# The first product of a graph network's edge network, with its two-row factors as three bfloat16 parts of eighteen rows

### Which function is being tuned?

```python
tw = edge_time[:, None] @ ta_w1 + ta_b1
tw = jax.nn.relu(layer_norm(tw, ta_ln_w, ta_ln_b))
tw = jnp.clip(jnp.tanh(tw @ ta_w2 + ta_b2), -3.0, 3.0)
...
e = (ea @ W_edge).reshape(-1, HEADS, C)
a_edge = (e * att_edge).sum(-1)
```

### Which lines change?

Both factors are split into three bfloat16 parts (each part is the rounding of what the parts before it left). The product of line 890 becomes one bfloat16 product with 18 rows of contraction: the six rows of edge parts, read three times, against each of the three weight parts. A set of masks from the partition number picks the weight part for each row. The edge parts are stored in memory as bfloat16, and each super-tile's load reads them with a threefold broadcast, 18 rows of 4 KB where it was 2 rows of 8 KB. The loads of the weights go to more rows, and the small loads that had semaphores of their own are counted with the others.

```diff
-    NCONST, N_E_IN, N_W_IN = 14, 26, 22
+    NCONST, N_E_IN, N_W_IN = 14, 26, 33
...
-    rate_d = dram("rate_d", (2, EP))
+    rate_d = dram("rate_d", (6, EP), BF16)
...
-                             (lhs2[0:1, :], A["L1_gnn_ta_w1"]), (lhs2[1:2, :], row_of(A["L1_gnn_ta_b1"])),
-                             (lnwb[:, :], spread(A["L1_gnn_ta_ln_w"], 2)), (taw2[:, :], A["L1_gnn_ta_w2"]),
+                             *((lhs[r:r + 3, :], A["L1_gnn_ta_w1"].to_broadcast([3, P])) for r in (0, 6, 12)),
+                             *((lhs[r:r + 3, :], spread(A["L1_gnn_ta_b1"], 3)) for r in (3, 9, 15)),
+                             (lnwb[:, :], spread(A["L1_gnn_ta_ln_w"], 18)), (taw2[:, :], A["L1_gnn_ta_w2"]),
...
-                sp.dma_start(rate_d.rearrange("a (q c) -> q a c", c=ROW), ef[:, 0:7:6, :]).then_inc(S("ef_out"), 16)
+                sp.dma_start(rate_d.rearrange("a (q c) -> q a c", c=ROW), rate16).then_inc(S("ef_out"), 16)
...
-                sp.dma_start(rateb[h], rate_d[:, ds(s * GPS * ROW, GPS * ROW)]).then_inc(S(f"rate_in{h}"), 16)
+                sp.dma_start(rateb[h], rate_d.rearrange("a (s n) -> a s n", n=GPS * ROW)[:, ds(s, 1), :].rearrange("a s n -> a (s n)").unsqueeze(0).to_broadcast([3, 6, GPS * ROW])).then_inc(S(f"rate_in{h}"), 16)
...
-            act.wait_ge(S("ta_in"), 16 * 6)
+            act.wait_ge(S("w_in"), 16 * N_W_IN)
...
-                    pe.matmul(bank(4), lhs2[:, :], rateb[h][:, gg % GPS * ROW:(gg % GPS + 1) * ROW], start=True, stop=True).then_inc(S("m1"), 1)
+                    pe.matmul(bank(4), lhs16[:, :], rateb[h][:, gg % GPS * ROW:(gg % GPS + 1) * ROW], start=True, stop=True).then_inc(S("m1"), 1)
...
-            pe.wait_ge(S("d0_in"), 16)
+            pe.wait_ge(S("w_in"), 16 * N_W_IN)
             pe.wait_ge(S("qtpad"), 1)
             pe.wait_ge(S("Wm"), 1)
+            pe.wait_ge(S("lhs"), 1)
...
+                yield
+                step(v.tensor_copy(part16[:, 0, :], lhs[:, :]))
+                step(v.tensor_tensor(lhs[:, :], lhs[:, :], part16[:, 0, :], ALU.subtract))
+                yield
+                step(v.tensor_copy(part16[:, 1, :], lhs[:, :]))
+                step(v.tensor_tensor(lhs[:, :], lhs[:, :], part16[:, 1, :], ALU.subtract))
+                yield
+                c.did(v.tensor_copy(part16[:, 2, :], lhs[:, :]))
+                c.did(v.tensor_scalar(part[:, 0:1], ipart[0:18, :], -5.5, None, ALU.is_gt))
...
+                step(v.scalar_tensor_tensor(lhs[:, :], part16[:, 1, :], part[:, 1:2], lhs[:, :], ALU.mult, ALU.add))
+                v.scalar_tensor_tensor(lhs16[:, :], part16[:, 2, :], part[:, 2:3], lhs[:, :], ALU.mult, ALU.add).then_inc(S("lhs"), 1)
...
-                    v.tensor_tensor(ef[:, 0, :], ef[:, 6, :], EW, ALU.mult).then_inc(S("ef_rows"), 1)
-            v.wait_ge(S("d0_in"), 16)
+                    c.did(v.tensor_tensor(ef[:, 0, :], ef[:, 6, :], EW, ALU.mult))
+            v.wait_ge(S("ef_sb"), 8)
+            c.wait()
+            for a in range(2):
+                r = ef[:, 6 * a, :]
+                for k in range(2):
+                    step(v.tensor_copy(rate16[:, 3 * a + k, :], r))
+                    step(v.tensor_tensor(r, r, rate16[:, 3 * a + k, :], ALU.subtract))
+                r = v.tensor_copy(rate16[:, 3 * a + 2, :], r)
...
+            v.wait_ge(S("w_in"), 16 * N_W_IN)
```

More of the change, by code:

```diff
@@ L144, in build @@
         ef = node[0:Q, 0:10 * ROW].rearrange("p (a c) -> p a c", c=ROW)
+        rate16 = node[0:Q, ROW:4 * ROW].bitcast(BF16).rearrange("p (a c) -> p a c", c=ROW)
         zero_rows = node[0:Q, 10 * ROW:11 * ROW]
@@ L153, in build @@
         aeb = ring[0:H2, free1:free1 + GPS * ROW]
-        rateb = [ring[0:2, at + 6 * ROW + i * GPS * ROW:at + 6 * ROW + (i + 1) * GPS * ROW] for i in range(2)]
+        rateb = [ring[0:18, at + 6 * ROW + i * GPS * ROW // 2:at + 6 * ROW + (i + 1) * GPS * ROW // 2].bitcast(BF16) for i in range(2)]
         assert at + 6 * ROW + 2 * GPS * ROW <= (NT + 1) * NW
@@ L234, in build @@
         taw2 = sb("taw2", [P, P])
-        lhs2 = sb("lhs2", [2, P])
-        lnwb = sb("lnwb", [2, P])
+        lhs = sb("lhs", [18, P])
+        lhs16 = sb("lhs16", [18, P], BF16)
+        part16 = sb("part16", [18, 3, P], BF16)
+        part = sb("part", [18, 3])
+        lnwb = sb("lnwb", [18, P])
         tacol = sb("tacol", [P, 2])
@@ L247, in build @@
         ticks = sb("ticks", [P, 4])
-        lhm = sb("lhm", [2, 1])
+        lhm = sb("lhm", [18, 1])
         blk = sb("blk", [Q, TPR])
@@ L319, in _ @@
             with nc.allow_non_contiguous_dma("one destination per tile"):
-                sp.dma_start(d0[0:1, :], A["dst"].unsqueeze(0)[:, 0:E:P]).then_inc(S("d0_in"), 16)
-                sp.dma_start(tacol[:, 0:1], A["L1_gnn_ta_ln_b"].unsqueeze(1)).then_inc(S("ta_in"), 16)
-                sp.dma_start(tacol[:, 1:2], A["L1_gnn_ta_b2"].unsqueeze(1)).then_inc(S("ta_in"), 16)
+                sp.dma_start(d0[0:1, :], A["dst"].unsqueeze(0)[:, 0:E:P]).then_inc(S("w_in"), 16)
+                sp.dma_start(tacol[:, 0:1], A["L1_gnn_ta_ln_b"].unsqueeze(1)).then_inc(S("w_in"), 16)
+                sp.dma_start(tacol[:, 1:2], A["L1_gnn_ta_b2"].unsqueeze(1)).then_inc(S("w_in"), 16)
                 for a in range(2):
-                    sp.dma_start(lncol[:, a:a + 1], A["L1_gnn_ip_ln_w"][a * P:(a + 1) * P].unsqueeze(1)).then_inc(S("ta_in"), 16)
-                    sp.dma_start(lncol[:, 2 + a:3 + a], A["L1_gnn_ip_ln_b"][a * P:(a + 1) * P].unsqueeze(1)).then_inc(S("ta_in"), 16)
+                    sp.dma_start(lncol[:, a:a + 1], A["L1_gnn_ip_ln_w"][a * P:(a + 1) * P].unsqueeze(1)).then_inc(S("w_in"), 16)
+                    sp.dma_start(lncol[:, 2 + a:3 + a], A["L1_gnn_ip_ln_b"][a * P:(a + 1) * P].unsqueeze(1)).then_inc(S("w_in"), 16)
             def kv_zero():
@@ L1417, in edge_moments @@
                 yield
-                step(v.tensor_reduce(lhm[:, :], lhs2[:, :], AX.X, ALU.add))
+                step(v.tensor_reduce(lhm[:, :], lhs[:, :], AX.X, ALU.add))
                 step(v.tensor_scalar(lhm[:, :], lhm[:, :], 1.0 / P, None, ALU.mult))
                 yield
-                step(v.tensor_scalar(lhs2[:, :], lhs2[:, :], lhm[:, 0:1], None, ALU.subtract))
-                step(v.tensor_tensor(lhs2[:, :], lhs2[:, :], lnwb[:, :], ALU.mult))
+                step(v.tensor_scalar(lhs[:, :], lhs[:, :], lhm[:, 0:1], None, ALU.subtract))
+                step(v.tensor_tensor(lhs[:, :], lhs[:, :], lnwb[:, :], ALU.mult))
                 yield
@@ L1433, in edge_moments @@
                 v.tensor_scalar(ef[:, 6, :], ef[:, 6, :], EPS, None, ALU.add).then_inc(S("rvar"), 1)
+                yield
[7 more added lines that the diff above has]
+                c.did(v.tensor_scalar(part[:, 0:1], ipart[0:18, :], -5.5, None, ALU.is_gt))
+                c.did(v.tensor_scalar(part[:, 1:2], ipart[0:18, :], -5.5, None, ALU.is_lt))
+                step(v.tensor_scalar(part[:, 2:3], ipart[0:18, :], -11.5, None, ALU.is_lt))
+                step(v.tensor_tensor(part[:, 1:2], part[:, 1:2], part[:, 2:3], ALU.subtract))
+                yield
+                step(v.tensor_scalar(lhs[:, :], part16[:, 0, :], part[:, 0:1], None, ALU.mult))
+                step(v.scalar_tensor_tensor(lhs[:, :], part16[:, 1, :], part[:, 1:2], lhs[:, :], ALU.mult, ALU.add))
+                v.scalar_tensor_tensor(lhs16[:, :], part16[:, 2, :], part[:, 2:3], lhs[:, :], ALU.mult, ALU.add).then_inc(S("lhs"), 1)
                 yield
@@ L1463, in _ @@
                     step(v.reciprocal(ef[:, 6, :], ef[:, 6, :]))
-                    v.tensor_tensor(ef[:, 0, :], ef[:, 6, :], EW, ALU.mult).then_inc(S("ef_rows"), 1)
-            v.wait_ge(S("d0_in"), 16)
+                    c.did(v.tensor_tensor(ef[:, 0, :], ef[:, 6, :], EW, ALU.mult))
[7 more added lines that the diff above has]
+                r = v.tensor_copy(rate16[:, 3 * a + 2, :], r)
+                if a == 0:
+                    c.did(r)
+                else:
+                    r.then_inc(S("ef_rows"), 1)
+            v.wait_ge(S("w_in"), 16 * N_W_IN)
             v.tensor_scalar(b0[:, :], d0[:, :], 7, None, ALU.arith_shift_right).then_inc(S("b0"), 1)
```

### What did one profiled run look like?

How to read it: one execution, slowest core, us unless ns; L and a number is a source line. 1 busy time by engine, 2 the same in 40 slices (tenths; PEclk the granted TensorE clock), 3 DMA queues, 4 the chain that set the end, 5 groups by cost and what they waited for, 6 DMA issues and landing times.

```text
span 2251.6 us, 34978 instructions
## 1 busy us (share of the span) xinstructions
PE 1570.2 (70%) x10204; PEld 1160.3 (52%) x10205; DVE 1461.1 (65%) x3861; ACT 731.5 (32%) x1076; POOL 1389.6 (62%) x1449
## 2 busy tenths in 40 slices
PE   5989999899994587656650688865766505888653
PEld 2644444444442586555540577764555505777642
DVE  5825555454556885548978777755589887777555
ACT  2323333333331463467750100002667601000015
POOL 1057777777773140057777777777477777777770
PEclk9989999889996698775655899987566557999875
DMA  3876555555552684035552412221155625212111
GB/s 112 357 254 174 150 151 163 148 148 161 148 152 61 211 278 145 0 99 141 136 150 65 135 53 53 53 53 24 60 162 139 145 65 165 53 52 53 52 31 29
DMA packets 153056, 269.27 MB, mean 120 GB/s; under 512 B 30211, under 2 KB 97932, under 8 KB 144325
## 3 DMA queue, kind: packets, MB, share of 16 engines
q1 hardware_dynamic: 99500, 151.23, 21.2%
q0 software_dynamic: 51744, 112.80, 18.7%
q10 hardware_dynamic: 1722, 4.07, 0.8%
HBM read 191.17 MB, written 76.81 MB: 119 GB/s over the span
## 4 chain that ended last, share of the span: by engine, by line
POOL 35%; PE 21%; issue 14%; DVE 12%; DMA 10%; ACT 7%; SPq 1%; DVEq 0%; POOLq 0%; ACTq 0%
POOL ring L570 23%; POOL ring L515 11%; PE ps L950 5%; PE ps L965 4%; DMA src<-lo_d 4%; PE ps L850 2%; DMA ring<-kv_table,idx 2%; DMA v_spill<-ring 2%; DVE ring L1699 1%; ACT oh L740 1%; DMA ring<-v_spill 1%; PE ps L899 1%; PE ps L890 1%; ACT oh L742 1%; DVE node L1163 1%
## 5 line engine op out<-in xcount | busy, mean ns | idle before, releaser
L570 POOL DMA_INDIRECT ring<-row_table,idx x832 | 816.0, 981 | 253.6 <-issue 252.1
L950 PE MATMUL ps<-ring,wk 128*128 128x128 f32 x3328 | 455.0, 293 | 167.2 <-DVE wk L1710 160.1
L950 PEld LDWEIGHTS ps<-ring,wk 128*128 128x128 f32 x3328 | 416.7, 202 | 205.3 <-issue 204.3
L515 POOL DMA_INDIRECT ring<-kv_table,idx x416 | 407.1, 979 | 128.9 <-issue 125.0
L1710 DVE TENSOR_SCALAR wk<-iota,relbT 128x256 f32<-128x256 f32 x832 | 276.1, 378 | 162.1 <-PE ps L950 158.4
L1070 PE MATMUL ps<-A,oh 128*128 128x100 bf16 x2496 | 207.9, 270 | 129.8 <-ACT oh L742 115.0
L1070 PEld LDWEIGHTS ps<-A,oh 128*128 128x128 bf16 x2496 | 187.2, 134 | 150.2 <-issue 114.9
L1484 DVE COPY ring<-ps 8x512 f32<-8x512 f32 x103 | 69.9, 679 | 199.2 <-PE ps L869 199.2
L549 POOL DMA_INDIRECT starts_d<-nst,starti x50 | 50.6, 1011 | 189.2 <-DVE nst L1305 177.6
L770 ACT ACTIVATE ps<-weights 128x512 f32<-128x512 f32 (+1 forms) x8 | 4.1, 516 | 502.4 <-DVE ring L1699 502.4
L1632 DVE TENSOR_REDUCE weights<-wk 128x800 f32 (+1 forms) x104 | 164.1, 1578 | 0.1
(11 more groups left out here) (280 smaller groups left out, 2295.9 us busy)
## 6 DMA issues: line engine op xcount, KB each, us to landing
v_spill<-ring SPq DMA_DIRECT2D x26, 1024.0 KB
ring<-v_spill SPq DMA_DIRECT2D x26, 1024.0 KB
src<-lo_d SPq DMA_DIRECT2D x104, 256.0 KB
kv_table<-ring SPq DMA_DIRECT2D x16, 1024.0 KB, 3.9
ring<-row_table,idx POOLq DMA_INDIRECT x832, 2.5
kv_table<-node SPq DMA_DIRECT2D x8, 1024.0 KB, 4.3
ring<-kv_table,idx POOLq DMA_INDIRECT x440, 2.9
starts_d<-node SPq DMA_DIRECT2D x2, 1664.0 KB
```

The source lines that it names most:

```text
L515: pool.indirect_dma_start(kv_buf[h][:, j, :], None, kv_table, bass.IndirectOffsetOnAxis(ap=idx[:, h * SUP + j:h * SUP + j + 1], axis=0)).t ...
L570: pool.indirect_dma_start(rows[:, s, j, :], None, row_table[l], bass.IndirectOffsetOnAxis(ap=idx[:, s * SUP + j:s * SUP + j + 1], axis=0)) ...
L950: mm = pe.matmul(acc[:, ds(block * P + half * P, P)], onehot[:, half * P:(half + 1) * P], row, start=False, stop=True, skip_group_check=True)
```

### What were the times without the change?

| what | value |
| --- | --- |
| median of 3 runs | 2255.33 us (2250.59 to 2256.99) |
| the profiled execution's own time | 2253.38 us |
| its span | 2251.6 us |
| busy share: PE, PEld, DVE, ACT, POOL | 70%, 52%, 65%, 32%, 62% |
| mean granted TensorE clock | 0.81 of full speed |

### What was expected?

The prediction took GpSimd's gathers to bound the loop, at 20.8 us a super-tile. It summed 2255.3 - 3.2 (last super-tile) + 0.5 (start) to about 2252.5 us, with a range of 2244 to 2260 us.

### Did it help?

Run time stayed within half a per cent, down by 0.45%.

The kernel after takes 2244.67 us (median of 6 runs, 2241.47 to 2246.47), the kernel before 2255.34 us in its 6 runs (2250.59 to 2256.99). The ratio is 0.9955 with an interval of 0.9942 to 0.9968, so 10.7 us less by the medians. The profiled execution of the kernel after took 2244.88 us (span 2243.0 us), 8.5 us less than the profiled one of before.

What follows compares the result with a forecast made beforehand.

Steps and rivals of the forecast that it cites:

- What sets the pace: Loop with the changed product: GpSimd's gathers pace it at 20.8 us a super-tile; in 25 super-tiles TensorE's saving becomes waiting.
- The step that failed: Loop's 25 super-tiles before the last: GpSimd's period stays 20.8 us, so the shorter product only lengthens TensorE's wait for gathers.
- the mean of 979 ns: Gathers in the loop: GpSimd issues 416 of 979 ns; sixteen with their idle gaps make 20.6 us.
- The last super-tile: After the last gathers landed, the only super-tile to pass the saving on: 4 times 0.8, about 3.2 us less.
- The start: Before the loop: splitting adds VectorE work and more small loads, up to 1 us on the path there.
- The rival to slower: Longer idle keeps TensorE's clock low for whole super-tiles: about 6 us a group, 80 us more, 2335 us; chance 0.09.
- The way to faster: Loop: part of GpSimd's idle time hangs on TensorE after all, giving over 0.3% faster; chance 0.15.
- the case that had been given a chance of 0.15: Whole kernel: faster by over 0.3%, against 0.76 for within 0.3% and 0.09 for slower.

Runs made afterwards that it cites:

- run 26: Not a label: "In that run 26 gathers" counts gathers in the kernel before with one input of its one-hots read from PSUM; 2233.29 us, ratio 0.9922.

### Why was the prediction right on the pace and wrong on the gathers?

**What sets the pace.** The prediction said that GpSimd, not the fuller TensorE, paces the loop, and that most of TensorE's saving only turns into waiting. It holds. TensorE lost 75.4 us of busy time, its wait for gathers rose from 43.8 to 98.4 us, and the kernel gained 10.7 us by the medians, 8.6 us of span in the two profiled executions.

**The step that failed.** The prediction wrote that "GpSimd's period stays 20.8 us", and put any gain in the loop ahead of the last super-tile at nothing. The period did not stay: by the small operations that open the super-tiles, the mean period was 20.94 us before and 20.74 us after. From the first to the last gather that is 4.1 us. The excess of the gathers over 0.945 us each fell from 14.0 to 7.1 us, and about 3 us of that came back as longer gaps between gathers. The 4.1 us are the largest part of the 8.6 us; 2.2 us came behind the last gather, 1.5 us ahead of the first, and 0.7 us in the rest of the program. The prediction took the mean of 979 ns for a property of the gather. It was 945 ns and a part that depends on what VectorE does when a gather starts.

**The main cause.** The loop became 4.1 us shorter up to the last gather because fewer of GpSimd's gathers were held up by VectorE. Each group has a VectorE operation that builds a one-hot of 512 columns in 0.68 us from two inputs in SBUF. A gather that starts early in it, or up to 0.04 us ahead of it, can last up to 1.53 us instead of 0.95. With one input of these one-hots read from PSUM, the excess went from 14.0 to 0.8 us, and the kernel before took 0.9922 (0.9904 to 0.9940) of its time, with the product as it was. In that run 26 gathers still started in the first 0.4 us of a one-hot, and none lasted over 0.948 us. So it is what the one-hot reads, and not only when it runs, that costs the gathers time. The input that came from PSUM was also float32 in place of bfloat16, which no run separates. With the same edit the kernel after took 0.9936 (0.9917 to 0.9955). So without these collisions the change has no measurable effect on the time. In the two traces with this edit the loop still ends 2.9 us earlier with it, near the 3.2 us of the forecast, but only 0.7 us of that lies behind the last gather, where the forecast put all of it.

What the change did was to shorten TensorE's period for a group from 4.54 to 3.84 us, and with it to move the one-hots to other places among the gathers' starts, which are 1.25 us apart. Before, 34 gathers started in the first 0.4 us of a one-hot, and they hold 11.6 us of the excess; after, 9 did, with 3.3 us. With the bfloat16 product issued four times (4.45 us) there were 26 of these, the excess was 12.2 us again and the time 0.9997 of that before. With it issued twice (4.03 us, still less TensorE work than before) there were 55, the excess was 17.1 us, and the time 1.0013 (0.9995 to 1.0030) where the plain change has 0.9955 (0.9942 to 0.9968). The gain in the loop is therefore not a return on TensorE's saved time, though the 2.2 us behind the last gather are. It comes from a TensorE period at which few gathers happen to start early in a one-hot, and so it is luck. The counts at five periods, in no order of TensorE's work, bear this out, but each comes from one trace, and how much it varies between executions is not known. That the ratio of TensorE's period to the 1.25 us decides it is an inference, and why 3.84 us is a good value and 4.03 us a bad one was not worked out.

The Trainium skill, "SBUF — State Buffer", section "Who interferes with whom", says that a VectorE instruction with two SBUF inputs contends with a GpSimd instruction that reads SBUF (not with one that only writes it), and that one with at most one SBUF input, outside the 2-port modes, does not. The traces agree, with 14.0 us of excess against 0.8 us. The same section of the Trainium skill says, as an inference, that a `tensor_tensor` takes only the read interface of the shared ports and so does not hold up the generation of descriptors; here a `tensor_tensor` lengthened a gather from 0.95 to 1.46 us, and the measurement decides.

**The last super-tile.** The prediction had 4 times 0.8, or 3.2 us; the stretch from the last gather's start to the loop's end shrank by 2.2 us. The product's share of a group went down by 0.7 us (4.54 to 3.84 us), not 0.8: the product after the bfloat16 one starts 0.36 us behind it, where 0.25 us was estimated. And the first of the four groups gained only 0.3 us. It took 5.99 us after (672.90 to 678.89 us) and 6.31 us before:

```profile
678.37 0.65 PE ps L885 x4
...
684.68 0.48 PE ps L885 x4
```

After, TensorE had waited 6.7 us for the last gathers and ran from 672.9 to 677.0 us at a granted clock of 0.50, the 1.2 GHz level. Before, it had waited 2.5 us, and had a granted clock of 1.00 until 680.0 us and of 0.61 in the 3 us behind that. The last gathers also took 0.2 us longer to land.

**The start.** Up to 1 us of delay was allowed for the splitting; the first gather started 1.5 us earlier, so no delay by the splitting is seen. Nor need the 1.5 us be the change's. In the trace before, the granted clock was 0.51 from 114 to 116 us, the 1.2 GHz level, after TensorE had been idle for 2.3 us up to 112.6 us, and eight small products took 1.92 us; in the trace after it was idle for 2.0 us there, the granted clock stayed at 1.00, and the eight took 1.05 us. With the kernel before and only the one-hots' input moved, the first gather came at 130.6 us, and in the kernels with further bfloat16 products between 129.5 and 132.3 us.

**The rival to slower.** The prediction feared a clock that stays low through the longer waits, for whole super-tiles, at about 6 us a group. One group took that long, the 5.99 us above, and the next two took 3.84 and 3.83 us. The granted clock in the loop went from 0.94 to 0.90 of full speed, and TensorE still waited for the gathers in 25 super-tiles of 26.

**The way to faster.** It was named as idle time of GpSimd that might hang on TensorE, at 0.15. The right engine was named, but it was busy time that moved. The median of 2244.67 us landed 0.7 us inside the lower end of the range, 7.8 us below the forecast, in the case that had been given a chance of 0.15. That it fell inside is no merit of the mechanism: the range held no term for the collisions.

### What carries over to other kernels?

When GpSimd issues gathers back to back and sets the pace, compare the mean of a gather with its shortest: the difference times the count is time to look for a cause of, and a timeline can point to the engine. Here a VectorE operation with both inputs in SBUF cost GpSimd time though VectorE was idle half of the time; moving one input to PSUM took away more here than the whole change of the product did (0.9922 against 0.9955). A small gain or loss from an engine off the critical path may be only a shift of phase. So vary that engine's work in both directions before believing that the saved work earned it.

### What did the runs show of the hardware that was not expected?

- In these traces a gather issue on GpSimd is lengthened only by what runs near its start. One that started 0.04 us after the one-hot began lasted 1.46 us, one 0.18 us after lasted 1.33 us; a one-hot that began 0.38 us after a gather's start left it at 0.95 us. It works the other way too: in the kernel before, 17 of the 104 one-hots start 0.21 to 0.23 us after a gather's start, as if they had waited for that part of it.
- Two one-hots back to back do not act as one of double length. With two in each group the excess was 21.2 us, between twice the 7.1 us and twice the 14.0 us that single ones cost, and one gather in 416 was held through both (2.21 us).
- A bfloat16 product of 18 rows and 512 columns takes 0.385 us as a record (median) where the float32 one of 2 rows took two records of 0.676 us in the mean.
